# Graph layer on eight cores: the last row block's adjacency blocks as whole 128x128 weights instead of two 64-column halves

## The edit

Each step of the last group becomes one multiplication, with the whole 128x128 adjacency block as weights and all 128 partitions of `last_ps` as output, in place of two with 64 weight columns each. The loads, the chunks, the ring and the endings stay as they are.

```diff
                 for s in range(c.steps):
                     j = c.first + s
-                    for nodes in HALVES:
-                        at = s * c.cols + nodes.start
-                        last = nc.tensor.matmul(last_ps[nodes, 0:D + 1], ring[:, c.slot, at:at + P // 2], xw[:, j, :],
-                                                start=False, stop=(j == NB - 1), skip_group_check=True)
+                    last = nc.tensor.matmul(last_ps[:, 0:D + 1], ring[:, c.slot, s * c.cols:(s + 1) * c.cols], xw[:, j, :],
+                                            start=False, stop=(j == NB - 1), skip_group_check=True)
                 last.then_inc(chunk_multiplied, 1)
```

## What the kernel has to compute

```
deg     = clip(sum(adj, axis=1) + 1, 1)             # adj: 8192 x 8192 of 0 and 1, float32
h_neigh = (adj @ x + x) / deg                       # x: 8192 x 64
z       = concat([x, h_neigh], axis=1) @ W + b      # W: 128 x 64
out     = relu(z)
out     = out / max(norm(out, axis=1), 1e-12)
result  = layernorm(x + out, axis=-1)
```

## Where the time went without the edit

| what | value |
|---|---|
| time, median of 3 runs | 124.35 us (123.24 to 125.13) |
| profiled execution: its own time | 124.79 us |
| its slowest core (core 5): span | 123.2 us |
| spans of the 8 cores | 119.2 to 123.2 us |
| PE busy on core 5 | 89.2 us (72%) |
| DVE busy | 73.1 us (59%) |
| chain that ended last, share of the span | DMA 67%, PE 10%, DVE 8%, issue 6% |

### One profiled run, no edit

How to read it: one execution, slowest core, us unless ns; L and a number is a source line. 1 busy time by engine, 2 the same in 40 slices (tenths; PEclk the granted TensorE clock), 3 DMA queues, 4 the chain that set the end, 5 groups by cost and what they waited for, 6 DMA issues and landing times.

```text
span 123.2 us, 2048 instructions; the slowest of 8 cores (119.2 to 123.2 us)
## 1 busy us (share of the span) xinstructions
PE 89.2 (72%) x744; PEld 51.9 (42%) x744; DVE 73.1 (59%) x90; ACT 21.4 (17%) x58; POOL 1.0 (1%) x9
## 2 busy tenths in 40 slices
PE   0000078899999999999999999978645599394810
PEld 0000022486464544456454558633112248394810
DVE  2000033777777777777789668989956695144052
ACT  0001400031203122220312330400204000044100
POOL 3000000000000000000000000000000000000000
PEclk9999999999999999999999999999999999959586
DMA  2998999999999999999999999999999999981200
GB/s 74 285 258 252 332 330 335 330 354 338 359 330 338 338 364 327 340 346 367 340 340 341 342 331 360 327 323 365 295 317 329 298 341 340 326 274 41 75 5 13
DMA packets 7786, 36.11 MB, mean 293 GB/s; under 512 B 992, under 2 KB 1760, under 8 KB 5600
## 3 DMA queue, kind: packets, MB, share of 16 engines
q1 hardware_dynamic: 7632, 35.92, 86.9%
q10 hardware_dynamic: 144, 0.07, 0.4%
HBM read 35.72 MB, written 0.26 MB: 292 GB/s over the span
## 4 chain that ended last, share of the span: by engine, by line
DMA 67%; PE 10%; DVE 8%; issue 6%; SPq 5%; ACT 1%; DVEq 0%; ACTq 0%
DMA ring<-adj 67%; PE last_ps L442 8%; SPq L194 5%; DVE sums L301 4%; PE hT_ps L431 1%; DVE sums L297 1%; DVE sums L313 1%; PE zn_ps L513 0%; PE deg_ps L527 0%; ACT hT L247 0%; SPq L187 0%; DVE out_sb L402 0%; ACT std L259 0%; DVE z L340 0%; DVE y L374 0%
## 5 line engine op out<-in xcount | busy, mean ns | idle before, releaser
L431 PE MATMUL hT_ps<-ring,x_sb 128*64 128x512 f32 (+1 forms) x256 | 55.6, 560 | 24.0 <-DMA ring<-adj 24.0
L301 DVE TENSOR_TENSOR sums<-sums,ring 128x2048 f32<-128x2048 f32 (+1 forms) x28 | 56.7, 2024 | 17.7 <-DMA ring<-adj 17.5
L431 PEld LDWEIGHTS hT_ps<-ring,x_sb 128*64 128x64 f32 x256 | 18.6, 138 | 47.3 <-issue 41.0
L297 DVE TENSOR_TENSOR sums<-ring 128x1024 f32<-128x1024 f32 (+1 forms) x4 | 4.3, 1089 | 15.3 <-DMA ring<-adj 15.3
L442 PE MATMUL last_ps<-xw,ring 128*64 128x65 f32 x256 | 11.3, 265 | 2.0 <-issue 2.0
L442 PEld LDWEIGHTS last_ps<-xw,ring 128*64 128x64 f32 x256 | 11.0, 179 | 2.4 <-issue 2.1
L460 PEld LDWEIGHTS last_ps<-identity,x_sb 128*128 128x128 f32 x64 | 7.7, 191 | 6.3 <-issue 6.3
L476 PEld LDWEIGHTS z_self_ps<-w_neigh_pair,x_pairs 128*128 128x128 f32 x64 | 7.8, 191 | 4.7 <-issue 4.7
L460 PE MATMUL last_ps<-identity,x_sb 128*128 128x128 f32 x64 | 9.3, 288 | 0.0
L476 PE MATMUL z_self_ps<-w_neigh_pair,x_pairs 128*128 128x128 f32 x64 | 9.1, 285 | 0.0
L241 ACT ACTIVATE xw<-z_self_ps 128x512 f32<-128x512 f32 x8 | 4.8, 599 | 19.0 <-PE z_self_ps L476 19.0
(11 more groups left out here) (43 smaller groups left out, 32.2 us busy)
## 6 DMA issues: line engine op xcount, KB each, us to landing
ring<-adj SPq DMA_DIRECT2D x16, 1024.0 KB, 32.0
ring<-adj SPq DMA_DIRECT2D x16, 768.0 KB, 28.1
ring<-adj SPq DMA_DIRECT2D x14, 256.0 KB, 11.9
x_sb<-x SPq DMA_DIRECT2D x1, 2048.0 KB, 10.5
ring<-adj SPq DMA_DIRECT2D x4, 128.0 KB, 15.4
out<-out_sb SPq DMA_DIRECT2D x1, 224.0 KB, 4.2
params_sb<-params ACTq DMA_DIRECT2D x1, 64.0 KB, 10.7
out<-out_sb SPq DMA_DIRECT2D x1, 32.0 KB, 1.5
```

The costliest lines, as they stand in the source:

```text
L297: nc.vector.tensor_tensor(to, src[:, 0:half], src[:, half:c.width], ALU.add).then_inc(chunk_summed, 1)
L301: nc.vector.tensor_tensor(part[:, :], part[:, :], src, ALU.add).then_inc(chunk_summed, 1)
L431: last = nc.tensor.matmul(hT_ps[g][half * D:(half + 1) * D, 0:c.cols], x_sb[:, j, :], ring[:, c.slot, s * c.cols:(s + 1) * c.cols], start= ...
```

## Forecast, written ahead of the run

The prediction took transfers to bound the kernel up to 100 us, then TensorE. From 102.5 us, 13.2 us of steps and 0.4 of degrees end TensorE at 116.1, not 117.6: 124.35 - 1.5, about 122.9 us, range 119.4 to 126.0.

## On the chip

Run time went up by 1.4%.

The time rose from 124.17 us (median of 4 runs, 123.24 to 125.13) to 125.88 us (median of 4 runs, 125.35 to 126.64). The ratio is 1.014, with a 95% interval of 1.008 to 1.020: slower by about 1.4%, and by about 2% at most.

A forecast was written before the change was run, and what follows sets the result against it.

The forecast's parts named there:

- the stops: In the last group TensorE twice stands about 2 us, read as late instruction fetches; the change removes both, 4.1 us.
- the clock: TensorE's granted clock in the last group, 0.50 after the first stop before the change; it should hold after it.
- the price of a load: In the last group a whole block's weights load every 0.11 us or so, two to a step: 0.22 us a step.
- TensorE, not the transfers, decides at the end of the kernel: Up to 100 us transfers set the span; then TensorE, still multiplying at 117.6 us, and VectorE's ending waits for it.
- the degrees: Multiplication records in TensorE's last stretch, counted at 0.4 us beside the 60 steps.
- the first block's end moves some 18 steps on: With 256 instructions fewer, the first block ends some 18 steps later, the next has come, and no second end follows.
- TensorE ends at 116.1 us instead of 117.6: TensorE's end in the last group comes 1.5 us sooner; 5.5 us of ending follow as before.
- the 60 that were counted: Steps of the last group from 102.5 us on, at 0.22 us each, taking 13.2 us.
- The strongest way to a slower kernel: In the last group the clock falls to 0.50 for 4 us or more, 0.44 us a step: 126.5 us.
- If whole loads hide behind each other: In the last group whole loads overlap like the halves'; TensorE follows the transfers to 111 us, time near 119.5 us.

The follow-up runs named there:

- the second pair: Both kernels run again unchanged on one chip, to compare the start of the last group: 123.65 us before the change and 125.81 us after, one run each.

## Looking back

### Why the prediction was right in its parts and wrong in its sum

The prediction was 122.9 us, 1.5 us faster; measured was 125.88 us, 1.7 us slower (ratio 1.014, 1.008 to 1.020). Its pieces, the stops, the clock and the price of a load, were read rightly; what the two sides come to for the slowest core was not.

**The main cause of the outcome: TensorE has to load 128 weight columns for every record, and that takes 0.112 us, longer than its 65 columns stream, so that a step costs 0.223 us where the two halves cost about 0.12 at full clock.** The last group, the stretch in which the adjacency block is the weight, then lasts 15.74 us on every core, however early its blocks arrive. Before, in two profiled executions, it lasted 14.03 and 12.90 us as a mean of the cores, stops and low clock included. With 64 weight columns loaded instead of 128 (half of the product left out), and the same number of instructions as after the change, it lasted 11.89 us and the kernel took 121.36 us: loads of half the width are 0.057 us apart. With 17 columns streamed in place of 65, the loads stayed 0.112 us apart while the clock was full: it is the load, not the stream.

The Trainium skill, page "TensorE: Matmul & The Clock Gate", section "LDWEIGHTS (loading the stationary operand)", gives a load's time as its columns divided by 1.2, in ns, which makes an estimate of 107 ns for 128 columns and 53 for 64. The traces agree nearly in the spacing: 112 and 57 ns from load to load.

Point by point:

- *TensorE, not the transfers, decides at the end of the kernel.* Right. After the change it decides even more: transfers ebb by 112 us on the slowest core and TensorE goes on to 119.5.
- *The stops of 2 us are late fetches, one per block of about 250 instructions.* Right. 128 waits that were already met, put at the head of TensorE's queue, moved the stop from the ninth record of the degrees to 59 records behind them, and in two executions of the kernel before all 16 first stops end 1.12 to 1.48 us after a 16,384-byte packet of the instruction queue has landed. The Trainium skill, page "Runtime: NRT & Kernel Launch", section "Instruction fetch mechanics", says that instructions come in blocks of 256 and that crossing a block's end is mostly hidden; the size agrees (256 instructions fewer go with one packet fewer), but hidden they were not here: TensorE stood 0.66 to 2.4 us at the first stop of the kernel before.
- *The change takes away both stops, because the first block's end moves some 18 steps on and the next block has come by then, and the clock holds.* Right: no idle time before any multiplication record of the group and clock 1.00 on all 8 cores, from 106 to 114 us. Where the end now lies shows in the kernel with half the weight columns, which has the same instructions and comes there sooner: one of its cores stood 0.45 us, 34 records (17 steps) behind the degrees, and went on 1.22 us after its packet had landed. On the slowest core after the change TensorE came to that place at about 113.2 us (109.43 + 34 x 0.112), and the packet had landed at 107.56.
- *A whole block costs 0.22 us a step.* Right (0.223).
- *TensorE ends at 116.1 us instead of 117.6, which is 1.5 us sooner for the kernel.* This is the step that failed, in both of its terms.
  - The gain was too large. The 117.6 us came from the one core on which the old group was longest: 16.42 us, with the clock low a second time in its last stretch (0.59 from 114 to 116 us). On the other seven it took 12.3 to 15.0 us, and the mean was 14.03. What the worst core saves is not what the kernel saves, because another core takes its place: in that same execution one core began the group at 102.06 us and ended it at 114.33; with a group of 15.74 us it would end at 117.80, already behind 117.62.
  - The price was too small. The new group was set at 116.1 - 101.2 = 14.9 us and lasted 15.74. Of these 0.8 us, 0.2 lie in the four steps ahead of the 60 that were counted, which grew too. The 60 steps and the degrees took 14.2 us instead of 13.6: 0.2 by 0.223 us a step instead of 0.22, the rest at the starts and ends of the stretches, which the sum left out.
  - Against the mean of the cores the two terms are 16.42 - 14.03 = 2.4 us and 0.8 us, together 3.2, as much as lies between -1.5 and +1.7. That they close so well is partly chance, for in that pair of executions the group also started 1.4 us later after the change. In the second pair, with the starts 0.11 us apart, the group grew by 2.8 us on the mean of the cores, and the time by 2.2 us, from 123.65 to 125.81.
- *The strongest way to a slower kernel: the clock falls in the new stretch too, for 4 us or more, which makes 126.5 us.* It didn't. The kernel came out slower at full clock, by the load alone. The sum didn't fit its 4 us either: the 126.5 - 122.9 = 3.6 us are lost only over some 16 steps of 0.44 us, which is 7 us at the low clock.
- *If whole loads hide behind each other, TensorE follows the transfers to 111 us and the time is near 119.5 us.* They don't hide: 0.112 us from load to load. The terms named don't add up to 119.5 either (111 us, 5.5 of ending and the 1.15 by which the time exceeds the span make 117.7); the kernel with half the weight columns, which did follow the transfers, took 121.36 us.

What the change gave and took can be set side by side. With the instructions few enough and the weights narrow (half of the product left out), the group lasted 11.9 us. The halves in the two executions stood 1.0 and 2.1 us above that, by stops and low clock; the whole blocks stand 3.85 us above it, by loads. A mixture that does all the work bears this out: whole blocks for 28 steps, to keep the instructions few, and halves for the other 36 lasted 12.09 us, without a stop, and the kernel took 122.43 us, 0.981 (0.974 to 0.988) of the kernel before over seven runs, of which the fastest took 122.44.

The metric softens the loss. The old stops and low clock fall unequally, and the slowest core counts: its span stood 123.2 against a mean of 120.5 us in the profiled execution before, and 125.1 against 123.6 after; in the second pair 122.0 against 120.0, and 124.3 against 122.9. There the mean span grew by 2.9 us: a typical core lost more than the kernel did.

### What to carry to other kernels

Before making multiplications fewer and larger, compare the weight load with the streaming: here 128 weight columns of float32 took 0.112 us a record and 65 streamed columns did not cover it, while halves of 64, in the two column halves by turns, came through at 0.03 us a record. When records are that short, count instructions as well: a block of about 250, used up in some 4 to 5.5 us, left TensorE standing for up to 2.4 us until the next came, and moving its end by 128 idle waits gave 121.83 us in one run, where the kernel before took 122.44 at its fastest. And when an irregular loss (a stop, a low clock) is to be saved, read it on all cores before it enters a sum: the slowest core of one execution shows its worst case, and once that core is cured another one sets the time.

### What the runs showed that was not expected

- With only 17 columns streamed per load, the granted clock fell to 0.50 (1.2 GHz) on all 8 cores although TensorE's matmul side was busy without a gap, and stayed there to the group's end; the loads went from 0.112 to about 0.21 us apart, and the kernel took 135.18 us. With 65 columns and the same loads the clock stayed at 1.00.
- The same stop in the instruction stream is followed by the low clock on some cores and not on others: in the first trace of the kernel before six of eight cores fell to 0.50 to 0.61 between 108 and 110 us, and two stayed at 1.00 after stops of 1.58 and 1.68 us; in the second trace three fell there, one of them after a stop of only 0.66 us. With the stop moved 59 records on, none fell between 106 and 114 us. What decides it stays open.
- Loads of 64 columns that all go to the same half come 0.057 us apart, and those that go to the two halves by turns 0.029 us ((1.98 - 0.14) / 63 for the 64 loads of the kernel before, core 5): as a load takes 0.14 us, the two halves' loads overlap each other.

```profile
102.44 1.98 PEld L442 LDWEIGHTS last_ps<-xw,ring 128*64 128x64 f32 x64
```
